# Expert blocks of a mixture-of-experts layer: the product turned round, its weights staged by a copy, the loop written out

## The chip, the cores and the metric

One Trainium2 chip, one core of it. The metric is the device time of one execution in microseconds (us); lower is better.

## The reference

Four layers on x of shape 8 x 256 x 256 (2048 tokens of 256 numbers), all fp32: attention A, a feed-forward layer with routed experts, attention B, and the same feed-forward layer again. Each adds its result to x. The routed part of the feed-forward layer, to which the change belongs:

```python
# E = 32 experts, K = 4 per token, H = 256, I = 128, C = 2 * N // E = 512 slots for each expert
buf = zeros((E, C, H)).at[sorted_eid, pos].set(x[tok], mode='drop')
gu = einsum('ech,ehf->ecf', buf, w13)        # w13: (E, 256, 256)
g, u = split(gu, 2, axis=-1)
act = silu(g) * u
eo = einsum('eci,eih->ech', act, w2)         # w2: (E, 128, 256)
routed = zeros_like(x).at[tok].add(eo[sorted_eid, pos] * weight)
```

## The kernel before

The five engines run their own instruction streams and meet at semaphores; the order on each engine is written out by hand. `build` runs attention A, the experts (`f1`), attention B, the experts again (`f2`) and `combine_and_store`; each of these is a block that all engines leave together. The routing and the shared expert lie inside the attention stages, which scatter the tokens' rows to the DRAM tensor `slots_in`.

`ffn_experts` works through 96 blocks of 128 slots (`BLOCKS`). Two tables in SBUF, made by the routing, say which expert owns block j (`owner`) and where its rows are (`place`). All weights, `w13` and `w2`, stay in SBUF. For a block:

- SP loads its rows [128 slots, 256] from DRAM (`load`, L1602), later stores the result (`store`, L1606);
- PE turns the rows over by two transposes (`turn`, L1627), ACT copies them to SBUF (`move_rows`, L1654);
- PE multiplies (`gate_up`, L1634): the turned rows are the stationary operand, the expert's `w13` the moving one with 256 columns, in two steps over the depth of 256. Gate and up stand side by side, slots on the partitions;
- ACT applies silu to the gate (L1659), DVE multiplies by up (`activate`, L1677);
- PE turns that product over (`turn_act`, L1641), ACT copies it (`move_act`, L1664), PE multiplies by `w2` (`down`, L1645), DVE copies the result out of PSUM (`move_out`, L1682).

In the first 16 blocks DVE also does `relocate` (L1690 to L1695), four small instructions on the slots of one token tile. An fp32 matmul of the program shows as two records of PE, each with its own weight load on PEld; an fp32 transpose as one.

`pipeline` writes the stages with delays 0, 1, 2, 3 behind one another: at step t PE does `turn(t)`, `gate_up(t-1)`, `turn_act(t-2)`, `down(t-3)`. Laps of 8 blocks (`RING`): laps 0 and 1 are written out, laps 2 to 11 are a hardware loop, and the last steps are written out again. At every lap PE and SP read 16 table entries into registers (`load_table`, L1569, L1570), from which the addresses of the weights and rows are formed. On PE this comes ahead of the lap's first `turn`, at t = 0, 8, ..., 96.

Of the kernel before, what the change touches and what calls it, by code (L numbers as in the profile page):

```python
# [11 lines left out]
ALU = mybir.AluOpType  # L12
ACT = mybir.ActivationFunctionType
# [6 lines left out]
P = 128  # L20
B, T, D = 8, 256, 256
NTOK = B * T
TILES = NTOK // P
KD = D // P
# [7 lines left out]
RING = 8  # L32
# [76 lines left out]


def pipeline(eng, n, stages, ring, at_lap=None):


    depth = max(d for d, _ in stages)

    def emit(t):
        if at_lap and t % ring == 0:
            at_lap(t // ring)
        for d, body in stages:
            if 0 <= t - d < n:  # L120
                body(t - d, (t - d) % ring, (t - d) // ring)

    first = -(-(depth + ring) // ring)
    last = n // ring
    for t in range(min(first, last) * ring):
        emit(t)
    if last > first:
        with eng.Fori(first, last) as lap:
            if at_lap:
                at_lap(lap)  # L130
            for u in range(ring):
                for d, body in stages:
                    off = u - d
                    body(lap * ring + off, off % ring, lap + off // ring)
    for t in range(max(first, last) * ring, n + depth):
        emit(t)
# [916 lines left out]
class BWeights:  # L1053
# [513 lines left out]
def load_table(eng, table, registers, lap, largest):  # L1567

    eng.load(registers, table[0:1, bass.ds(lap * RING, TABLE_PAD + RING)])  # L1569
    return [eng.snap(r, min_val=0, max_val=largest) for r in registers]  # L1570


def ffn_experts(nc, g, tag, load_next, wait_next):

    with ExitStack() as ctx:  # L1575
        m = Memory(nc, ctx, tag + "_experts")
        rows, rows_t = m.sb("rows", [P, RING, D]), m.sb("rows_t", [P, 4, KD, P])
        silu = m.sb("silu", [P, 4, INNER])
        act, act_t, res = m.sb("act", [P, 4, INNER]), m.sb("act_t", [P, 4, P]), m.sb("res", [P, RING, D])
# [5 lines left out]
        silu_ready, act_ready, act_turned, act_t_ready = m.sem("silu_ready"), m.sem("act_ready"), m.sem("act_turned"), m.sem("act_t_ready")  # L1585
# [6 lines left out]
        @block.sync  # L1592
        def _(sp):
            registers = [sp.alloc_register(f"{tag}_place{n}") for n in range(TABLE_PAD + RING)]
            place = []

            def next_places(lap):
                place[:] = load_table(sp, g.place, registers, lap, E * CAP // P)

            def load(j, s, lap):  # L1600
                wait(sp, turned, j - RING + 1)
                sp.dma_start(rows[:, s], g.slots_in[bass.ds(place[TABLE_PAD + s] * P, P), :]).then_inc(loads[s], 16)  # L1602

            def store(j, s, lap):
                sp.wait_ge(res_ready, j + 1)
                sp.dma_start(g.results[bass.ds(j * P, P), :], res[:, s]).then_inc(stores[s], 16)  # L1606

            pipeline(sp, BLOCKS, [(7, store), (0, load)], RING, next_places)
            for s in range(RING):
                sp.wait_ge(stores[s], 16 * (BLOCKS // RING))  # L1610

        @block.tensor
        def _(pe):
            registers = [pe.alloc_register(f"{tag}_owner{n}") for n in range(TABLE_PAD + RING)]
            owner = []

            def next_owners(lap):
                owner[:] = load_table(pe, g.owner, registers, lap, E - 1)

            def owner_of(s, delay):  # L1620
                return owner[TABLE_PAD + s if s < RING - delay else TABLE_PAD + s - RING]

            def turn(j, s, lap):
                pe.wait_ge(loads[s], lap * 16 + 16)
                wait(pe, rows_t_ready, j - 1)
                for k in range(KD):
                    last = nc.tensor.transpose(ps_t[:, s % 2, k * P:(k + 1) * P], rows[:, s, k * P:(k + 1) * P], ident)  # L1627
# [15 lines left out]
            def down(j, s, lap):  # L1643
                pe.wait_ge(act_t_ready, j + 1)
                nc.tensor.matmul(ps_o[:, s % 2, 0:D], act_t[:, s % 4], g.w2[:, bass.ds(owner_of(s, 3), 1), :].rearrange("p o f -> p (o f)"),  # L1645
                                 start=True, stop=True).then_inc(out_ready, 1)

            pipeline(pe, BLOCKS, [(0, turn), (1, gate_up), (2, turn_act), (3, down)], RING, next_owners)
        @block.scalar
        def _(act_e):  # L1650
            def move_rows(j, s, lap):
                act_e.wait_ge(turned, j + 1)
                wait(act_e, gu_ready, j - 3)
                nc.scalar.copy(rows_t[:, s % 4], ps_t[:, s % 2, 0:D].rearrange("p (k t) -> p k t", k=KD)).then_inc(rows_t_ready, 1)  # L1654

            def gate_silu(j, s, lap):
                act_e.wait_ge(gu_ready, j + 1)
                wait(act_e, act_ready, j - 3)
                nc.scalar.activation(silu[:, s % 4], ps_g[:, s % 2, 0:INNER], ACT.Silu).then_inc(silu_ready, 1)  # L1659
# [8 lines left out]
            pipeline(act_e, BLOCKS, [(0, move_rows), (1, gate_silu), (2, move_act)], RING)  # L1668
            if wait_next:
                wait_next(act_e)  # L1670

        @block.vector
        def _(dve):
            def activate(j, s, lap):
                dve.wait_ge(silu_ready, j + 1)
                wait(dve, act_turned, j - 3)
                nc.vector.tensor_tensor(act[:, s % 4], silu[:, s % 4], ps_g[:, s % 2, INNER:2 * INNER], ALU.mult).then_inc(act_ready, 1)  # L1677

            def move_out(j, s, lap):
                dve.wait_ge(out_ready, j + 1)  # L1680
                wait(dve, stores[s], lap * 16)
                nc.vector.tensor_copy(res[:, s], ps_o[:, s % 2, 0:D]).then_inc(res_ready, 1)  # L1682

            def relocate(j, s, lap):


                if not isinstance(j, int) or j >= TILES:
                    return
# [8 lines left out]
                for t in range(j, j + (4 if j == TILES - 1 else 1)):  # L1697
                    for n in (3, 2, 1, 0):
                        if 0 <= t - n < TILES:
                            if n:  # L1700
                                dve.wait_ge(done[n - 1], t - n + 1)
                            else:
                                wait(dve, summed, t - 1)
                            steps[n](t - n)

            pipeline(dve, BLOCKS, [(1, activate), (3, move_out), (0, relocate)], RING)
# [131 lines left out]
```

## Time and profile before

| | us |
|---|---|
| median of 3 runs | 1433.69 (1433.51 to 1436.54) |
| profiled execution | 1441.33 |
| its span, first to last instruction | 1439.6 |
| PE busy | 1105.6 |
| DVE busy | 786.6 |
| ACT busy | 710.2 |
| POOL busy | 580.2 |

The expert stages lie at about 406 to 604 us and 1163 to 1350 us of the span. Busy times are sums over stages that differ, so the rows below are read stage by stage. PE is the matmul engine's array, PEld its weight loads, PEldq and SPq the sequencers of PE and SP, DVE the vector engine, ACT the scalar engine, POOL GpSimd.

### The profile page before, as it was taken

The numbers are of one execution on the slowest core, as the hardware profiler recorded it, in microseconds if no ns is written. First come the engines' busy times: TensorE is split into PE (matmuls) and PEld (weight loads), VectorE is DVE, ScalarE is ACT, GpSimd is POOL, SyncE is SP. The second block draws the span as 40 slices with busy tenths as digits, with TensorE's granted clock in tenths as the row PEclk, the third lists the DMA queues.
The fourth block names the chain that finished last, engine by engine and source line by source line (L and its number), as shares of the span: only waits on it lengthen the run. The fifth ranks groups of instructions, "written<-read, shape, count | busy, mean of one in ns | idle before, by whom it ended". The sixth has DMA issues, their size and how long they took to land. (4 is left out here: it accounts for less than half of the span.)

```text
span 1439.6 us, 24183 instructions
## 1 busy us (share of the span) xinstructions
PE 1105.6 (77%) x6220; PEld 779.4 (54%) x6221; DVE 786.6 (55%) x2332; ACT 710.2 (49%) x2083; POOL 580.2 (40%) x709
## 2 busy tenths in 40 slices
PE   3577999998429989858989898888999359898300
PEld 2334555553227777635766666666777247777300
DVE  4455888873415333356677676776665344333333
ACT  3045777766214444336776767676677124444100
POOL 3023466667500000145555756665456310000376
PEclk8679999999659999969999999999999679999755
DMA  3766444522354444311001100110000234444344
GB/s 109 240 196 202 126 145 145 150 67 83 137 153 151 138 145 139 109 50 30 19 15 31 40 31 31 41 34 30 8 23 31 95 96 143 142 142 146 105 121 120
DMA packets 121039, 142.47 MB, mean 99 GB/s; under 512 B 14512, under 2 KB 110640, under 8 KB 119792
## 3 DMA queue, kind: packets, MB, share of 16 engines
q1 hardware_dynamic: 78192, 77.99, 18.3%
q0 software_dynamic: 12288, 33.57, 7.4%
q10 hardware_dynamic: 30464, 29.79, 6.5%
q8 instruction: 42, 0.69, 0.2%
q14 instruction: 53, 0.43, 0.1%
HBM read 76.02 MB, written 65.14 MB: 98 GB/s over the span
## 5 line engine op out<-in xcount | busy, mean ns | idle before, releaser
L1634 PE MATMUL f_experts_ps_g<-g_w,f_experts_rows_t 128*128 x768 | 203.4, 388 | 8.8 <-ACT f_experts_rows_t L1654 6.7
L1227 POOL TENSOR_SCALAR g_w<-g_w,b_share 128x256 f32<-128x256 f32 x128 | 137.8, 1076 | 119.7 <-DVE b_share L1495 117.3
L1677 DVE TENSOR_TENSOR f_experts_act<-f_experts_silu,f_experts_ps_g 128x128 f32<-128x128 f32 x192 | 55.3, 288 | 229.4 <-ACT f_experts_silu L1659 229.4
L974 DVE TENSOR_REDUCE a_row_max<-a_ps_m 128x2 bf16<-128x512 f32 (+1 forms) x192 | 129.6, 683 | 61.9 <-PE a_ps_m L747 60.5
L1220 POOL DMA_INDIRECT b_got<-results,g_slot_out x64 | 70.4, 1100 | 221.0 <-ACT b_weights_q_scale L1106 207.8
L1362 ACT ACTIVATE g_w<-b_ps_s,b_peak 128x256 f32<-128x256 f32 x256 | 119.5, 474 | 77.2 <-DVE b_peak L1502 76.9
L875 ACT ACTIVATE a_probs<-a_ps_s 128x512 f32<-128x512 f32 x192 | 113.9, 603 | 88.3 <-PE a_ps_s L715 87.9
L1728 POOL DMA_INDIRECT store_got<-results,g_slot_out x64 | 63.9, 999 | 212.1 <-PEq L1746 192.9
L1654 ACT COPY f_experts_rows_t<-f_experts_ps_t 128x256 f32<-128x256 f32 x192 | 71.4, 373 | 149.6 <-PE f_experts_ps_t L1627 115.6
L1634 PEld LDWEIGHTS f_experts_ps_g<-g_w,f_experts_rows_t 128*128 128x128 f32 x768 | 133.4, 194 | 21.7 <-issue 10.4
L1264 PE MATMUL b_ps_s<-b_k_t,b_weights_q_t 128*128 128x256 f32 x512 | 136.0, 389 | 1.2 <-ACT g_w L1362 1.2
L682 POOL TENSOR_SCALAR_AFFINE_SELECT a_probs<-a_probs 128x512 f32<-128x512 f32 x128 | 85.6, 676 | 114.3 <-ACT a_probs L875 113.7
L1627 PE MATMUL f_experts_ps_t<-g_consts,f_experts_rows 128*128 128x128 f32 x384 | 76.4, 282 | 63.0 <-DMA f_experts_rows<-slots_in 34.3
L1645 PE MATMUL f_experts_ps_o<-g_w,f_experts_act_t 128*128 x384 | 114.9, 381 | 0.0
L1264 PEld LDWEIGHTS b_ps_s<-b_k_t,b_weights_q_t 128*128 128x128 f32 x512 | 93.6, 195 | 22.4 <-issue 10.6
L1502 DVE TENSOR_REDUCE b_peak<-b_ps_s 128x2 f32<-128x512 f32 x128 | 87.7, 685 | 29.2 <-PE b_ps_s L1264 28.9
L1659 ACT ACTIVATE f_experts_silu<-f_experts_ps_g 128x128 f32<-128x128 f32 x192 | 53.2, 277 | 100.5 <-PE f_experts_ps_g L1634 100.5
L1627 PEld LDWEIGHTS f_experts_ps_t<-g_consts,f_experts_rows 128*128 128x128 f32 x384 | 53.1, 144 | 90.5 <-issue 39.9
L745 PE MATMUL a_ps_m<-a_k_t,g_w 72*128 72x128 bf16 (+1 forms) x512 | 79.9, 261 | 23.8 <-DMA g_w<-a_scratch 15.7
L1369 ACT COPY g_w<-b_ps_t 128x512 f32<-128x512 f32 x128 | 74.5, 592 | 42.2 <-PE b_ps_t L1288 42.0
L715 PE MATMUL a_ps_s<-g_w,a_k_t 73*128 73x512 bf16 x192 | 75.9, 398 | 16.5 <-DMA g_w<-a_max_t 14.4
L418 POOL DMA_INDIRECT slots_in<-b_r_xin,b_r_slot_in x64 | 68.1, 1064 | 37.3 <-DVE b_r_slot_in L413 20.4
(293 smaller groups left out, 2430.6 us busy)
## 6 DMA issues: line engine op xcount, KB each, us to landing
f_experts_rows<-slots_in SPq DMA_DIRECT2D x192, 128.0 KB, 2.1
results<-f_experts_res SPq DMA_DIRECT2D x192, 128.0 KB, 1.7
slots_in<-a_zeros ACTq DMA_DIRECT2D x8, 2048.0 KB, 8.7
g_w<-a_scratch SPq DMA_DIRECT2D x48, 192.0 KB
g_w<-in_w ACTq DMA_DIRECT2D x4, 2048.0 KB
g_w<-in_w SPq DMA_DIRECT2D x6, 1024.0 KB, 8.6
a_scratch<-a_parts_t SPq DMA_DIRECT2D x8, 512.0 KB, 3.2
a_k_t<-a_scratch SPq DMA_DIRECT2D x72, 32.0 KB
```

Of the source, the lines that this page charges most:

```text
L682: nc.gpsimd.affine_select(out=probs[:, v % PROBS], in_=probs[:, v % PROBS], compare_op=ALU.is_ge, fill=0.0, base=0, pattern=[[0, REP], [1, ...
L715: nc.tensor.matmul(ps_s[:, u % 2], k_t[0:KROWS + 1, b % K_RING, group, s_blk * P:(s_blk + 1) * P], q_t[0:KROWS + 1, b % 2, group * REP:(gr ...
L745: nc.tensor.matmul(bank[:, r], q_t[0:KROWS, b % 2, first + r, c * P:(c + 1) * P], k_t[0:KROWS, b % K_RING, group, 0:(c + 1) * P], start=(r ...
L875: nc.scalar.activation(probs[:, v % PROBS].rearrange("p r t -> p (r t)"), ps_s[:, v % 2], ACT.Exp, scale=float(DA) ** -0.5).then_inc(p_rea ...
L974: nc.vector.tensor_reduce(row_max[:, c, first:first + reps], ps_m[:, n % 2].rearrange("p (r s) -> p r s", s=(c + 1) * P), AX.X, ALU.max).t ...
L1227: nc.gpsimd.tensor_scalar(probs[:, n % PROBS, 0], probs[:, n % PROBS, 0], share[:, n % SMALL, 0:1], None, ALU.mult).then_inc(p_scaled, 1)
L1264: last = nc.tensor.matmul(ps_s[:, n % 2, c * T:(c + 1) * T], q_t[:, at(b, h), c], k_t[:, b % 2].rearrange("p c s -> p (c s)"), start=True, ...
L1362: last = nc.scalar.activation(probs[:, n % PROBS, c], ps_s[:, n % 2, c * T:(c + 1) * T], ACT.Exp, bias=peak[:, n % SMALL, c:c + 1], accum_ ...
L1502: nc.vector.tensor_reduce(peak[:, n % SMALL], ps_s[:, n % 2].rearrange("p (c s) -> p c s", c=2), AX.X, ALU.max, negate=True).then_inc(peak ...
L1627: last = nc.tensor.transpose(ps_t[:, s % 2, k * P:(k + 1) * P], rows[:, s, k * P:(k + 1) * P], ident)
L1634: last = nc.tensor.matmul(ps_g[:, s % 2, 0:2 * INNER], rows_t[:, s % 4, k], g.w13[:, bass.ds(owner_of(s, 1), 1), k, :].rearrange("p o f -> ...
L1645: nc.tensor.matmul(ps_o[:, s % 2, 0:D], act_t[:, s % 4], g.w2[:, bass.ds(owner_of(s, 3), 1), :].rearrange("p o f -> p (o f)"), start=True, ...
```

## The change

`ffn_experts` alone is changed. (1) `gate_up` takes the weights as the stationary operand and the turned rows as the moving one, 128 columns; gate and up are separate halves, so there are four matmuls for a block instead of two. The result comes out with the inner dimension on the partitions, as `down` needs it: `turn_act` and `move_act` are gone. (2) The weights come from `stage`, three buffers of [128, 512] fp32, which DVE fills by one copy for each block from the owner's `w13`; `gate_up` waits for it, and the copy waits until `gate_up` of three blocks before is done. (3) No hardware loop: every step is written out. The table is read 8 entries at a time into one of two register sets, by SP, PE and now DVE; on PE behind the lap's first `turn` instead of ahead of it, 12 times instead of 13. (4) Delays are 0, 1, 2 (down); SP issues `load(t)` ahead of `store(t-7)`.

```diff
@@ tensor
-            def gate_up(j, s, lap):
+            def gate_up(j):
                 pe.wait_ge(rows_t_ready, j + 1)
+                pe.wait_ge(staged, j + 1)
                 wait(pe, act_ready, j - 1)
-                for k in range(KD):
-                    last = nc.tensor.matmul(ps_g[:, s % 2, 0:2 * INNER], rows_t[:, s % 4, k],
-                                            g.w13[:, bass.ds(owner_of(s, 1), 1), k, :].rearrange("p o f -> p (o f)"), start=(k == 0), stop=(k == KD - 1))
+                for half in range(2):
+                    for k in range(KD):
+                        last = nc.tensor.matmul(ps_g[:, j % 2, half * P:(half + 1) * P],
+                                                stage[:, j % STAGES, k, half * INNER:(half + 1) * INNER],
+                                                rows_t[:, j % DEEP, k], start=(k == 0), stop=(k == KD - 1))
                 last.then_inc(gu_ready, 1)
-            def turn_act(j, s, lap):
-                pe.wait_ge(act_ready, j + 1)
-                wait(pe, res_ready, j - 1)
-                nc.tensor.transpose(ps_o[:, s % 2, D:D + P], act[:, s % 4], ident).then_inc(act_turned, 1)
...
-            pipeline(pe, BLOCKS, [(0, turn), (1, gate_up), (2, turn_act), (3, down)], RING, next_owners)
+            for t in range(BLOCKS + 2):
+                if t < BLOCKS:
+                    turn(t)
+                    if t % RING == 0:
+                        owners[t // RING] = table_lap(pe, g.owner, registers, t // RING, E - 1)
+                if 0 <= t - 1 < BLOCKS:
+                    gate_up(t - 1)
+                if t >= 2:
+                    down(t - 2)
@@ scalar
-            def move_act(j, s, lap):
-                act_e.wait_ge(act_turned, j + 1)
-                wait(act_e, out_ready, j - 3)
-                nc.scalar.copy(act_t[:, s % 4], ps_o[:, s % 2, D:D + P]).then_inc(act_t_ready, 1)
@@ vector
+            def stage_weights(j, owner):
+                wait(dve, gu_ready, j - STAGES + 1)
+                nc.vector.tensor_copy(stage[:, j % STAGES].rearrange("p k f -> p (k f)"),
+                                      g.w13[:, bass.ds(owner, 1)].rearrange("p o k f -> p (o k f)")).then_inc(staged, 1)
...
-            pipeline(dve, BLOCKS, [(1, activate), (3, move_out), (0, relocate)], RING)
+            for t in range(-1, BLOCKS + 2):
+                if t + 1 < BLOCKS:
+                    if (t + 1) % RING == 0:
+                        held = table_lap(dve, g.owner, registers, (t + 1) // RING, E - 1)
+                    stage_weights(t + 1, held[(t + 1) % RING])
+                if 0 <= t - 1 < BLOCKS:
+                    activate(t - 1)
+                if t >= 2:
+                    move_out(t - 2)
+                if 0 <= t < TILES + 3:
+                    relocate(t)
```

## Rows read from the trace of the kernel before

**Rows 1.** Table by stretch: us; busy (instructions) of PE, PEld, DVE, ACT, POOL; clock, DMA, GB/s.

```profile
464.00:582.00 118.00, 106.41 (x578) 87.59 (x577) 42.04 (x128) 51.58 (x192) 0.00 (x0) 1.00 0.46 142
1194.50:1340.00 145.50, 130.87 (x711) 107.69 (x710) 53.60 (x169) 63.62 (x237) 0.00 (x0) 1.00 0.46 143
```

**Rows 2.** Timeline of one steady block: start, length in us, engine, line, tile, count [idle before].

```profile
460.96 0.27 PE L1641 MATMUL f_experts_ps_o<-g_consts,f_experts_act 128*128 128x128 f32 x1
461.07 0.60 PE L1645 MATMUL f_experts_ps_o<-g_w,f_experts_act_t 128*128 x2
...
461.47 0.29 DVE L1677 TENSOR_TENSOR f_experts_act<-f_experts_silu,f_experts_ps_g 128x128 f32<-128x128 f32 x1 [0.97 <-ACT f_experts_silu L1659]
461.51 0.38 PE L1627 MATMUL f_experts_ps_t<-g_consts,f_experts_rows 128*128 128x128 f32 x2
...
461.73 1.03 PE L1634 MATMUL f_experts_ps_g<-g_w,f_experts_rows_t 128*128 x4
...
462.59 0.27 PE L1641 MATMUL f_experts_ps_o<-g_consts,f_experts_act 128*128 128x128 f32 x1
```

**Rows 3.** Timeline: first and last L1641 matmul of each expert stage, 96 of them each, same columns.

```profile
427.25 0.42 PE L1641 MATMUL f_experts_ps_o<-g_consts,f_experts_act 128*128 128x128 f32 x1
...
600.94 0.30 PE L1641 MATMUL f_experts_ps_o<-g_consts,f_experts_act 128*128 128x128 f32 x1 [0.61 <-DVE f_experts_res L1682]
...
1172.27 0.42 PE L1641 MATMUL f_experts_ps_o<-g_consts,f_experts_act 128*128 128x128 f32 x1
...
1346.05 0.30 PE L1641 MATMUL f_experts_ps_o<-g_consts,f_experts_act 128*128 128x128 f32 x1 [0.61 <-DVE f_experts_res L1682]
```

**Rows 4.** Timeline: L1641 on either side of a lap boundary written out, second stage.

```profile
1180.25 0.27 PE L1641 MATMUL f_experts_ps_o<-g_consts,f_experts_act 128*128 128x128 f32 x1
...
1183.01 0.27 PE L1641 MATMUL f_experts_ps_o<-g_consts,f_experts_act 128*128 128x128 f32 x1
```

**Rows 5.** Register loads, L1569 and L1570: durations ns min/median/max, first and last start.

```profile
L1569 PEldq TENSOR_LOAD <-g_owner x26: 1108/1328/1387, 406.5 to 1342.1; - x26
L1569 SPq TENSOR_LOAD <-g_place x24: 968/972/1173, 406.4 to 1323.4; - x24
...
L1570 PEldq FUSED_REGOPS  x26: 80/180/180, 407.9 to 1343.4; - x26
```

**Rows 6.** Timeline of PE: twelve short fp32 transposes behind one another, first and next.

```profile
1060.30 0.60 PE L1288 MATMUL b_ps_t<-g_consts,g_w 128*128 128x128 f32 x4
...
1061.61 0.60 PE L1264 MATMUL b_ps_s<-b_k_t,b_weights_q_t 128*128 128x256 f32 x2
```

**Rows 7.** Durations of L1634's own weight loads (ns min/median/max, first and last start).

```profile
L1634 PEld LDWEIGHTS f_experts_ps_g<-g_w,f_experts_rows_t x768: 186/190/337, 423.2 to 1344.3; 128*128 128x128 f32 x192
```

**Rows 8.** DVE groups by form (mean ns of one), and L1456's own durations.

```profile
L1502 DVE TENSOR_REDUCE b_peak<-b_ps_s 128x2 f32<-128x512 f32 x128 | 87.7, 685 | 29.2 <-PE b_ps_s L1264 28.9
L1497 DVE TENSOR_SCALAR g_w<-g_w,b_share 128x256 f32<-128x256 f32 x128 | 45.8, 358 | 4.5
...
L1450 DVE TENSOR_SCALAR b_veps<-b_mv 128x1 f32<-128x1 f32 x16 | 2.5, 154 | 0.6
...
L1456 DVE TENSOR_SCALAR b_xn<-g_x,b_mv,b_rstd x16: 394/406/567, 621.7 to 991.9; 128x256 f32<-128x256 f32 x16
```

**Rows 9.** Timeline of DVE within the first 16 blocks, second stage.

```profile
1185.99 0.28 DVE L1692 TENSOR_TENSOR f_experts_hot<-f_experts_hot,g_shift 128x128 f32<-128x128 f32 x1
1186.19 0.28 DVE L1690 TENSOR_TENSOR f_experts_hot<-g_consts,g_first 128x128 f32<-128x128 f32 x1
1186.78 0.29 DVE L1677 TENSOR_TENSOR f_experts_act<-f_experts_silu,f_experts_ps_g 128x128 f32<-128x128 f32 x1 [0.30 <-ACT f_experts_silu L1659]
```

**Rows 10.** Timeline of the second stage's ends: PE's first gate_up, last gate_up, last copy.

```profile
1168.27 2.07 PE L1634 MATMUL f_experts_ps_g<-g_w,f_experts_rows_t 128*128 x4
...
1343.77 1.13 PE L1634 MATMUL f_experts_ps_g<-g_w,f_experts_rows_t 128*128 x4 [1.08 <-DVE f_experts_act L1677]
...
1347.53 0.42 DVE L1682 COPY f_experts_res<-f_experts_ps_o 128x256 f32<-128x256 f32 x1 [0.20 <-PE f_experts_ps_o L1645]
```

More of the change, by code:

```diff
@@ L108, in then @@
         self.eng.wait_ge(self.sem, self.i * self.per + self.k)
[L111 to L136, printed above, removed]
 class Memory:
@@ L1593, in _, with load @@
         def _(sp):
[L1594 to L1600, printed above, removed]
+            registers = [[sp.alloc_register(f"{tag}_place{n}_{r}") for r in range(RING)] for n in range(2)]
+            def load(j, place):
                 wait(sp, turned, j - RING + 1)
-                sp.dma_start(rows[:, s], g.slots_in[bass.ds(place[TABLE_PAD + s] * P, P), :]).then_inc(loads[s], 16)
@@ L1604, in store @@
-            def store(j, s, lap):
+                sp.dma_start(rows[:, j % RING], g.slots_in[bass.ds(place * P, P), :]).then_inc(loads[j % RING], 16)
+            def store(j):
                 sp.wait_ge(res_ready, j + 1)
-                sp.dma_start(g.results[bass.ds(j * P, P), :], res[:, s]).then_inc(stores[s], 16)
-            pipeline(sp, BLOCKS, [(7, store), (0, load)], RING, next_places)
+                sp.dma_start(g.results[j * P:(j + 1) * P, :], res[:, j % RING]).then_inc(stores[j % RING], 16)
@@ L1609, in _ @@
+            for t in range(BLOCKS + RING - 1):
+                if t < BLOCKS:
+                    if t % RING == 0:
+                        places = table_lap(sp, g.place, registers, t // RING, E * CAP // P)
+                    load(t, places[t % RING])
+                if t >= RING - 1:
+                    store(t - RING + 1)
             for s in range(RING):
-                sp.wait_ge(stores[s], 16 * (BLOCKS // RING))
+                sp.wait_ge(stores[s], 16 * LAPS)
         @block.tensor
@@ L1613, in _ @@
         def _(pe):
[L1614 to L1624, printed above, removed]
+            registers = [[pe.alloc_register(f"{tag}_owner{n}_{r}") for r in range(RING)] for n in range(2)]
@@ L1625, in turn, with owner_of @@
+            owners = {}
+            def owner_of(j):
+                return owners[j // RING][j % RING]
+            def turn(j):
+                pe.wait_ge(loads[j % RING], 16 * (j // RING + 1))
                 wait(pe, rows_t_ready, j - 1)
                 for k in range(KD):
-                    last = nc.tensor.transpose(ps_t[:, s % 2, k * P:(k + 1) * P], rows[:, s, k * P:(k + 1) * P], ident)
+                    last = nc.tensor.transpose(ps_t[:, j % 2, k * P:(k + 1) * P], rows[:, j % RING, k * P:(k + 1) * P], ident)
@@ L1649, in _, with move_rows @@
         @block.scalar
         def _(act_e):
-            def move_rows(j, s, lap):
+            def move_rows(j):
                 act_e.wait_ge(turned, j + 1)
-                wait(act_e, gu_ready, j - 3)
-                nc.scalar.copy(rows_t[:, s % 4], ps_t[:, s % 2, 0:D].rearrange("p (k t) -> p k t", k=KD)).then_inc(rows_t_ready, 1)
-            def gate_silu(j, s, lap):
+                wait(act_e, gu_ready, j - DEEP + 1)
+                nc.scalar.copy(rows_t[:, j % DEEP], ps_t[:, j % 2, 0:D].rearrange("p (k t) -> p k t", k=KD)).then_inc(rows_t_ready, 1)
@@ L1673, in _, with activate, move_out, relocate @@
         def _(dve):
-            def activate(j, s, lap):
+            registers = [[dve.alloc_register(f"{tag}_staged{n}_{r}") for r in range(RING)] for n in range(2)]
+            def stage_weights(j, owner):
+                wait(dve, gu_ready, j - STAGES + 1)
+                nc.vector.tensor_copy(stage[:, j % STAGES].rearrange("p k f -> p (k f)"),
+                                      g.w13[:, bass.ds(owner, 1)].rearrange("p o k f -> p (o k f)")).then_inc(staged, 1)
+            def activate(j):
                 dve.wait_ge(silu_ready, j + 1)
-                wait(dve, act_turned, j - 3)
-                nc.vector.tensor_tensor(act[:, s % 4], silu[:, s % 4], ps_g[:, s % 2, INNER:2 * INNER], ALU.mult).then_inc(act_ready, 1)
-            def move_out(j, s, lap):
+                wait(dve, out_ready, j - DEEP + 1)
+                nc.vector.tensor_tensor(act_t[:, j % DEEP], silu[:, j % DEEP], ps_g[:, j % 2, P:2 * P], ALU.mult).then_inc(act_ready, 1)
+            def move_out(j):
                 dve.wait_ge(out_ready, j + 1)
[L1681 to L1688, printed above, removed]
+                wait(dve, stores[j % RING], 16 * (j // RING))
+                nc.vector.tensor_copy(res[:, j % RING], ps_o[:, j % 2, 0:D]).then_inc(res_ready, 1)
+            def relocate(j):
                 wide = [P, TOPK, E]
@@ L1696, in relocate @@
                 done = (found, shifted, summed)
[L1697 to L1704, printed above, removed]
-            pipeline(dve, BLOCKS, [(1, activate), (3, move_out), (0, relocate)], RING)
+                for n in (3, 2, 1, 0):
+                    if 0 <= j - n < TILES:
+                        if n:
+                            dve.wait_ge(done[n - 1], j - n + 1)
+                        else:
+                            wait(dve, summed, j - 1)
+                        steps[n](j - n)
+            for t in range(-1, BLOCKS + 2):
[9 more added lines that the diff above has]
+                    relocate(t)
             dve.wait_ge(relocated, TILES)
```

34 lines of the change are left out of this document (21 added, 13 removed).

## The prediction

> **What bounds the kernel now.** I read the table by stretch first: over 118 us and 145.5 us in the middle of the two expert stages PE is busy for 106.4 and 130.9 us (90%), at full clock; DVE is busy for 36%, ACT for 44%, the DMA share is 0.46 [rows 1]. So the experts run at PE's pace, and what is taken from PE there is taken from the time.
>
> Then the timeline of one block. L1641 starts at 460.96 and again at 462.59: 1.63 us, all of it PE's: 0.11 for the transpose of the product, 0.44 for `down`, 0.22 for `turn`, 0.86 for the four records of `gate_up` [rows 2]. DVE's multiply had 0.97 us of idle time before it, so DVE is not late.
>
> Third, the first and last L1641 of each stage: 173.69 us apart in the first, 173.78 in the second, with 95 intervals [rows 3]. 95 x 1.63 = 154.9, so 18.8 and 18.9 us are something else: the 12 lap boundaries, 1.57 us each. The boundary that is written out costs 2.76 - 1.63 = 1.13 [rows 4]; ten others have the hardware loop's branch as well. The cause is the register load, 1.33 us on PE's sequencer, then 0.18 us of register work (0.97 on SP) [rows 5]: PE works off what was queued, about 0.6 us, and stands.
>
> **The change part by part.**
>
> *The transpose of the product goes.* 192 blocks x 0.11 = -21.1 us, as PE sets the pace.
>
> *`gate_up` turned round.* 4 fp32 matmuls of 128 columns are 8 records and 8 weight loads, against 4 and 4 of 256 columns. By columns it is the same: 4 x 0.215 = 8 x 0.1075 = 0.86. The question is whether a load each 0.11 us keeps up. The trace has twelve 128-column records in a row, each with its own load, from 1060.30 to 1061.61: 0.109 each [rows 6]. These are transposes, whose loads are recorded shorter; L1634's take 190 ns [rows 7]. But two of L1645's recorded loads already start 0.11 apart, as its first matmul starts 0.11 behind L1641's [rows 2]. Bounds: 0.109 a record (no cost) and 0.190 (nothing of a load overlaps the next). I take 0.109, where the nearest row is. Cost 0; the block becomes 1.63 - 0.11 = 1.52.
>
> The Trainium skill (TensorE: Matmul & The Clock Gate, LDWEIGHTS) has a load take its columns over 1.2 GHz, 107 ns for 128, whatever moves behind it. The row's 0.109 agrees. Load and stream would be equal with nothing to spare; the sum by it is the one here.
>
> *ACT.* The copy L1664 goes. ACT was idle for over half of both stretches [rows 1]: 0.
>
> *Lap boundaries.* The branch goes; the load is of 8 registers, not 16, and stands behind `turn` instead of ahead of it. Where the boundary is written out, load, register work and first weight load are 1.33 + 0.18 + 0.2 = 1.71, of which 0.6 is covered (1.71 - 1.13). Now: 0.09 less of register work, 0.1 more for `gate_up`'s third wait, and queued ahead are `down` and `turn` (0.66) instead of `down` and the transpose (0.55), so about 1.1 a boundary. Bounds: 1.45 (only `turn` queued) and 0.4 (the load halves with its registers; the trace has none of 8). Behind the load on PE are `gate_up`, `down` and the next `turn`, and for them wait ACT and DVE. There are 11 exposed boundaries for each stage: 12.1 us. At t = 0 PE now loads behind `turn(0)`: in the first stage the wait for ACT hides it, in the second `gate_up(0)`, which began at 1168.27 [rows 10], starts some 0.9 later. The thirteenth load, ahead of the last `gate_up`, is gone. -18.8 - 18.9 + 24.2 + 0.9 = -12.6 us. SP's load is shorter than PE's and its rows are fetched 7 blocks ahead; `load(t)` now in front of `store(t-7)` moves no wait onto PE: 0.
>
> *The tail.* From the last `gate_up` (1343.77) to the end of the last copy (1347.53 + 0.42) are 4.18 us [rows 10]: then SP's store, and the next stage. Without transpose and copy: `gate_up` 1.13 [rows 10], silu and multiply 2 x 0.29 (silu put at the multiply's row), `down` 0.60, copy 0.42 [rows 2, 10], and 0.15 between them (an estimate): 2.88. 0.22 of the difference stands under the transposes: 1.08 for each stage, -2.2 us.
>
> *The staging copy on DVE.* 128 x 512 fp32, SBUF to SBUF; no row has it. L1497 takes 0.358 for 256 elements with one pointer scalar; L1456 with two takes 0.394 at least, so I put a pointer at 0.036; an instruction of one element takes 0.154 [rows 8]. 0.154 + 2 x (0.322 - 0.154) = 0.49. Bounds: 0.35 (the row of half the width) and 0.69 (L1502, 512 elements from PSUM). In a plain block DVE does 0.29 + 0.42 + 0.49 = 1.20 of 1.52, and staging is a block ahead of the multiply: hidden. If it weren't, all of it would be PE's wait. Its register load (12 a stage, up to 1.4 us) falls on a boundary where PE stands too: 0.
>
> In the first steps, with `relocate`, DVE has no such room. Before, it idled for 0.30 of 1.63, and an instruction of 0.28 starts 0.20 behind the last [rows 9], so it fills 1.25. With the copy, 0.41 by the same overlap, 1.66 against PE's 1.52. Over 19 steps 0.14 x 19 = 2.7, less the 0.7 by which the multiply may be late (PE asks for it 1.52 behind its `gate_up`, silu and multiply need 0.8): +2.0 for each stage, +4.0 us. Late next is then the multiply, and `down` waits for it. Behind the copy's wait for `gu_ready` stand `activate` and `move_out`; it asks for a `gate_up` two steps old and is free.
>
> Sum: -21.1 - 12.6 - 2.2 + 4.0 = -31.9 us. The profiled execution took 1441.3 (its span is 1439.6); that makes 1409.4. The runs' median lies 7.6 lower, at 1433.7: **1402 us**.
>
> **The rivals.**
>
> *A. Weight loads set the pace (slower).* If a load of 0.190 doesn't overlap the next, the 1536 records (8 x 192) cost 0.081 more each: +124 us, 1526. It decides from 31.9 / 1536 = 0.021 on, at 0.130 a record. For it: no row has ordinary fp32 records of 128 columns in series. Against: 0.109 in a row of twelve [rows 6]. The Trainium skill (same page, Back-to-back issue gap) gives 81 ns for each pair of load and 128-column matmul where the matmul alone would take 56; by that ratio, which the twelve don't show, it would be an estimated 0.158 and some +75 us, slower. Chance 0.06.
>
> *B. PE's queue runs dry (it doesn't do what it says).* Twelve pairs of load and matmul, four or five waits and a register sum must be issued in 1.52 us. The twelve in rows 6 had no staging wait between them. If the period stays 1.63, the 21.1 us are lost: 1423. Chance 0.08.
>
> *C. DVE binds.* The copy takes 0.69: 1.86 a step with `relocate`, 0.34 x 19 - 0.7 = 5.8 for each stage, 11.6 instead of 4.0: 1410. Elsewhere 1.40 of 1.52 still fits. Chance 0.10.
>
> *D. The register load goes with the number of registers.* 0.66 instead of 1.33, 23 exposed ones: -15, 1387. Against it: 16 registers take 0.97 on SP and 1.33 on PE, so number is not all. The Trainium skill (Runtime: NRT & Kernel Launch, Instruction fetch mechanics) has about 200 ns a register; for 16 that is 3.2 us, and the rows have 0.97 to 1.39. Chance 0.10.
>
> **How the numbers follow.** Forecast 0.62, with its own range 1394 to 1409; the rest, 0.04, is a clock that falls, or the unrolled code being fetched late. The forecast, C and D hold 0.82: 1386 to 1415, which takes in boundaries of 1.45 us (+8). A measurement of this kernel tells 0.2% (2.9 us) from no change. B and all the others but A are faster by more than that: faster 0.92, within it 0.02, slower 0.06.
>
> **What would show it.** L1641's line is gone; `gate_up` shows 1536 records, 0.11 apart; a plain block 1.52 us; boundaries about 2.6 us between equal instructions; DVE's copy near 0.49; the first 16 blocks at about 1.6; each stage shorter by some 16 us and everything else unchanged. Wrong it would be if `gate_up`'s records were wider than 0.13, or if PE waited for `stage` in plain blocks.

## The result: 1381.6 us, below the range

Measured: 1381.59 us, median of 4 runs (1379.8 to 1386.04), against 1434.03 of the kernel before (4 runs, 1433.51 to 1436.54). The ratio is 0.9636, 95% interval 0.961 to 0.9661: 52.4 us less, where 31.9 were forecast. The profiled execution took 1379.8 us, its span is 1378.1.

The page of the kernel after: the line of the busy times, and three groups (busy us, mean ns of one | idle us before them and what ended it).

```profile
PE 1077.1 (78%) x6796; PEld 792.1 (57%) x6796; DVE 842.3 (61%) x2524; ACT 681.3 (49%) x1891; POOL 581.5 (42%) x709
...
L1614 PE MATMUL f_experts_ps_g<-f_experts_rows_t,f_experts_stage 128*128 128x128 f32 x1536 | 206.5, 278 | 7.5 <-ACT f_experts_rows_t L1640 7.2
L1614 PEld LDWEIGHTS f_experts_ps_g<-f_experts_rows_t,f_experts_stage 128*128 128x128 f32 x1536 | 189.8, 194 | 8.7 <-ACT f_experts_rows_t L1640 7.6
...
L1663 DVE COPY f_experts_stage<-g_w 128x512 f32 x192 | 80.4, 420 | 32.5 <-issue 30.4
```

`gate_up` is now L1614, the staging copy L1663, `down` L1622, `turn` L1605, `activate` L1669. PE is busy for 1077 us, 28.5 less than before, while the time fell by 52: some of the gain is not work that went, but time in which PE stood.

The table by stretch, inside the two stages as in [rows 1], shows it:

```profile
464.00:550.00 86.00, 86.00 (x670) 80.43 (x669) 54.01 (x168) 36.12 (x111) 0.00 (x0) 1.00 0.56 172
1150.00:1280.00 130.00, 129.86 (x1006) 120.96 (x1006) 86.30 (x288) 54.32 (x167) 0.00 (x0) 1.00 0.55 169
```

PE is busy for 86.00 of 86 and 129.86 of 130 us. Before, it was 90%: the missing tenth was the lap boundaries, and in these stretches they cost nothing now.

One steady block, timeline of PE, ACT and DVE, which answers to [rows 2]:

```profile
480.40 0.60 PE L1622 MATMUL f_experts_ps_o<-g_w,f_experts_act_t 128*128 x2
480.60 0.28 ACT L1645 ACTIVATE f_experts_silu<-f_experts_ps_g 128x128 f32<-128x128 f32 x1 [0.52 <-PE f_experts_ps_g L1614]
...
480.83 0.38 PE L1605 MATMUL f_experts_ps_t<-g_consts,f_experts_rows 128*128 128x128 f32 x2
480.91 0.29 DVE L1669 TENSOR_TENSOR f_experts_act_t<-f_experts_silu,f_experts_ps_g 128x128 f32<-128x128 f32 x1 [0.59 <-ACT f_experts_silu L1645]
...
481.05 1.06 PE L1614 MATMUL f_experts_ps_g<-f_experts_rows_t,f_experts_stage 128*128 128x128 f32 x8
481.11 0.42 DVE L1674 COPY f_experts_res<-f_experts_ps_o 128x256 f32<-128x256 f32 x1
...
481.45 0.42 DVE L1663 COPY f_experts_stage<-g_w 128x512 f32 x1
...
481.94 0.60 PE L1622 MATMUL f_experts_ps_o<-g_w,f_experts_act_t 128*128 x2
```

`down` starts at 480.40 and again at 481.94: 1.545 us a block, not the 1.52 of the forecast. `gate_up`'s eight records take 481.94 - 481.05 = 0.89, 0.1115 each; four of 256 columns took 0.866. DVE has its multiply, the result copy and the staging copy (0.42) in the block, and room left.

The lap boundary at t = 56, where PE reads the registers, answers to [rows 4] and [rows 5]: first the two DVE instructions that release PE's last waits ahead of the load, then PE, then the register loads (ns min/median/max, first and last start):

```profile
505.85 0.42 DVE L1674 COPY f_experts_res<-f_experts_ps_o 128x256 f32<-128x256 f32 x1
...
507.19 0.29 DVE L1669 TENSOR_TENSOR f_experts_act_t<-f_experts_silu,f_experts_ps_g 128x128 f32<-128x128 f32 x1 [0.59 <-ACT f_experts_silu L1645]
```

```profile
507.33 1.06 PE L1614 MATMUL f_experts_ps_g<-f_experts_rows_t,f_experts_stage 128*128 128x128 f32 x8
508.22 0.60 PE L1622 MATMUL f_experts_ps_o<-g_w,f_experts_act_t 128*128 x2
508.66 0.38 PE L1605 MATMUL f_experts_ps_t<-g_consts,f_experts_rows 128*128 128x128 f32 x2
508.88 0.39 PE L1614 MATMUL f_experts_ps_g<-f_experts_rows_t,f_experts_stage 128*128 128x128 f32 x2
```

```profile
L1541 PEldq TENSOR_LOAD <-g_owner x1: 592/592/592, 507.8 to 507.8; - x1
```

```profile
L1541 SPq TENSOR_LOAD <-g_place x24: 520/525/720, 405.7 to 1264.5; - x24
L1541 DVEq TENSOR_LOAD <-g_owner x24: 593/598/917, 405.8 to 1269.8; - x24
L1541 PEldq TENSOR_LOAD <-g_owner x24: 587/592/791, 412.9 to 1270.3; - x24
```

The load starts at 507.77 and ends at 508.36; 0.15 of register work and two waits follow. The next instruction behind it, `gate_up`, starts at 508.88, which is 1.55 behind the one before (507.33): no stall. What hides it is the length of the queue: when the load begins, PE still has the rest of one `gate_up`, a `down` and a `turn` to do, until 508.88. That is 1.11 us of lead (how far the queued work of PE reaches beyond the point in time where its sequencer is). The load can't begin before the sequencer has passed the last wait ahead of it. That is `down`'s wait for DVE's multiply, which ended at 507.48; the load followed at 507.77. The wait for a result copy hasn't gone with `turn_act`: it stands in `down` now, and the copy that it asks for (505.85) had ended at 506.27, 1.2 us before that multiply. And a load of 8 registers takes 0.59 on PE, not 1.33 (16 registers, [rows 5]); on SP 0.53 and 0.97.

The ends of the second stage, last `gate_up` and last copy, which answer to [rows 10]:

```profile
1283.52 1.05 PE L1614 MATMUL f_experts_ps_g<-f_experts_rows_t,f_experts_stage 128*128 128x128 f32 x8
...
1286.08 0.42 DVE L1674 COPY f_experts_res<-f_experts_ps_o 128x256 f32<-128x256 f32 x1 [0.54 <-PE f_experts_ps_o L1622]
```

1286.50 - 1283.52 = 2.98, against 4.18.

By stages, in the profiled executions (us; a stage from its first to its last `gate_up`; the tail from there to the end of the last result copy; between the stages, from that end to the second stage's first `turn`; lap excess is what the blocks around laps 1 to 11 take over 88 plain blocks, from the starts of ACT's silu):

| | before | after | difference |
|---|---|---|---|
| plain block | 1.628 | 1.546 | -0.082 |
| first stage | 175.41 | 148.75 | -26.7 |
| second stage | 175.50 | 149.31 | -26.2 |
| tails | 4.17, 4.18 | 2.99, 2.99 | -2.4 |
| lap excess | 17.96, 18.46 | 0.90, 1.06 | -34.5 |
| between the stages (code not changed) | 564.19 | 559.32 | -4.9 |

The stages and tails make -55.2. The last row can't be told from chance: over the ten profiled executions of this study that stretch, whose code is the same in all, took 558.7 to 565.7 us. The medians differ by 52.4, 2.8 less than stages and tails in these two executions; that is within the wander of this stretch, and isn't laid to a cause.

### The profile page after: what moved, and what is told of

It is laid out like the page before. It is cut to its first block and busy times, and to the rows that moved or that the text cites. A ratio compares the mean times of both kernels' runs of the same rounds, so it can differ in the third digit from the quotient of the medians.

```text
span 1378.1 us, 23815 instructions
## 1 busy us (share of the span) xinstructions
PE 1077.1 (78%) x6796; PEld 792.1 (57%) x6796; DVE 842.3 (61%) x2524; ACT 681.3 (49%) x1891; POOL 581.5 (42%) x709
## 5 line engine op out<-in xcount | busy, mean ns | idle before, releaser
L1614 PE MATMUL f_experts_ps_g<-f_experts_rows_t,f_experts_stage 128*128 128x128 f32 x1536 | 206.5, 278 | 7.5 <-ACT f_experts_rows_t L1640 7.2
L1614 PEld LDWEIGHTS f_experts_ps_g<-f_experts_rows_t,f_experts_stage 128*128 128x128 f32 x1536 | 189.8, 194 | 8.7 <-ACT f_experts_rows_t L1640 7.6
L1669 DVE TENSOR_TENSOR f_experts_act_t<-f_experts_silu,f_experts_ps_g 128x128 f32<-128x128 f32 x192 | 55.2, 288 | 104.4 <-ACT f_experts_silu L1645 104.2
L1622 PE MATMUL f_experts_ps_o<-g_w,f_experts_act_t 128*128 x384 | 115.5, 383 | 0.7 <-DVE f_experts_act_t L1669 0.7
L1663 DVE COPY f_experts_stage<-g_w 128x512 f32 x192 | 80.4, 420 | 32.5 <-issue 30.4
L1605 PE MATMUL f_experts_ps_t<-g_consts,f_experts_rows 128*128 128x128 f32 x384 | 75.0, 278 | 31.1 <-DMA f_experts_rows<-slots_in 31.0
L1605 PEld LDWEIGHTS f_experts_ps_t<-g_consts,f_experts_rows 128*128 128x128 f32 x384 | 54.5, 143 | 51.7 <-DMA f_experts_rows<-slots_in 32.9
```

What stands on the lines that cost most here:

```text
L1605: last = nc.tensor.transpose(ps_t[:, j % 2, k * P:(k + 1) * P], rows[:, j % RING, k * P:(k + 1) * P], ident)
L1614: last = nc.tensor.matmul(ps_g[:, j % 2, half * P:(half + 1) * P], stage[:, j % STAGES, k, half * INNER:(half + 1) * INNER], rows_t[:, j % ...
L1622: nc.tensor.matmul(ps_o[:, j % 2, 0:D], act_t[:, j % DEEP], g.w2[:, bass.ds(owner_of(j), 1), :].rearrange("p o f -> p (o f)"), start=True, ...
L1663: nc.vector.tensor_copy(stage[:, j % STAGES].rearrange("p k f -> p (k f)"), g.w13[:, bass.ds(owner, 1)].rearrange("p o k f -> p (o k f)")) ...
```

## The experiments

All ratios are to the kernel before, run beside them (its medians there 1437.3 and 1436.4 us, 7 runs each). The times of the kernel before and of the changed kernel are those of the result, where the kernel before took 1434.03. So 2 to 3 us between times of this table say nothing, and the ratios are what can be compared. Lap excess as above, first and second stage; the 3.47 of half the slots includes blocks at the lower clock.

| kernel | us | ratio, 95% | plain block | lap excess |
|---|---|---|---|---|
| before | 1434.03 | | 1.628 | 17.96, 18.46 |
| before, written out | 1424.59 | 0.992 (0.9904 to 0.9937) | 1.628 | 12.88, 12.92 |
| the same, 8 registers | 1408.21 | 0.9816 (0.9787 to 0.9845) | 1.628 | 4.20, 4.59 |
| the same, four result banks | 1399.62 | 0.9736 (0.9711 to 0.9761) | 1.628 | 0.38, 1.13 |
| **after** | 1381.59 | 0.9636 (0.961 to 0.9661) | 1.546 | 0.90, 1.06 |
| after, load of 16 | 1396.48 | 0.9722 (0.9693 to 0.9752) | 1.546 | 6.95, 6.90 |
| after, load ahead of turn | 1383.75 | 0.9628 (0.96 to 0.9656) | 1.546 | 1.45, 0.95 |
| after, half the slots | 1390.88 | 0.9679 (0.965 to 0.9708) | 1.546 | 3.47, 0.91 |
| after, POOL issues | 1374.33 | 0.9561 (0.9531 to 0.9592) | 1.546 | 0.96, 0.89 |
| the same, early registers | 1373.76 | 0.9565 (0.9547 to 0.9583) | 1.546 | 0.24, 0.16 |

My theory after the result: a boundary costs the load's length, plus some 0.4 us of register work, waits and first weight load, less the lead that PE's sequencer has when the load begins; and the lead is set by the last semaphore that the sequencer had to wait for ahead of the load. The rivals: the hardware loop was the cost, or the load's place.

### The length of the load

```diff
-            registers = [[... for r in range(RING)] for n in range(2)]
+            registers = [[... for r in range(2 * RING)] for n in range(2)]
...
-                        owners[t // RING] = table_lap(pe, ...)
+                        owners[t // RING] = wide_lap(t // RING)   # loads 16, uses the last 8
```

> The changed kernel, but PE's register load at each lap reads 16 registers, of which the last 8 are used, as the load before the change did. Theory (the stall at a lap is the load's length less the lead that PE's sequencer has): a load of 16 takes 1.33 us instead of 0.59, the lead is that of the changed kernel, which a load of 0.59 just uses up; so each lap boundary costs 0.7 us more, some 22 exposed ones: +15 us, about 1397. Rival (the boundary went because the code is written out and the load stands behind the turn; its length doesn't matter): 1382, within 0.2% of the changed kernel.

Measured: 1396.48 us; by the ratios, 0.9722 against 0.9636, that is 12.4 us above the changed kernel, and the intervals don't touch. PE's timeline at one boundary (the load starts at 485.81), and the load's durations:

```profile
486.27 0.60 PE L1626 MATMUL f_experts_ps_o<-g_w,f_experts_act_t 128*128 x2
486.70 0.38 PE L1609 MATMUL f_experts_ps_t<-g_consts,f_experts_rows 128*128 128x128 f32 x2
487.43 0.68 PE L1618 MATMUL f_experts_ps_g<-f_experts_rows_t,f_experts_stage 128*128 128x128 f32 x4 [0.34 <-DVE f_experts_act_t L1673]
```

```profile
L1599 PEldq TENSOR_LOAD <-g_owner x24: 1102/1252/1432, 413.2 to 1286.9; - x24
```

`turn` starts at 486.70 and `gate_up` at 487.43, where 0.22 separates them in a plain block: PE stands for 0.51. The queue is the same as in the changed kernel, only the load is 0.65 longer. Place and writing-out are those of the changed kernel too, so the rival is out.

### The place of the load

```diff
             for t in range(BLOCKS + 2):
                 if t < BLOCKS:
-                    turn(t)
                     if t % RING == 0:
                         owners[t // RING] = table_lap(pe, g.owner, registers, t // RING, E - 1)
+                    turn(t)
```

> The changed kernel, but PE's register load stands ahead of the lap's turn, as it did before the change, instead of between turn and gate_up. Theory (the load is hidden because PE's sequencer may run ahead as far as its waits allow, and the multiply's semaphore comes a good deal before PE is through its queue): the load of 0.59 us plus 0.15 of register work is still nearly covered; with the 0.22 us of turn no longer queued ahead of it, at most 0.2 us a boundary: 1382 to 1387. Rival (the place between turn and gate_up is what removed the stall): the boundary costs again most of the 1.1 us seen before: +20, about 1402.

Measured: 1383.75 us, a ratio whose interval covers that of the changed kernel. Of the 18 boundaries of laps 3 to 11 in both stages six cost something, 0.01 to 0.27 us each (those of laps 1 and 2 are DVE's, below); the first stage is 2.0 us longer, most of it at its start, the second 0.2. The place is worth some 2 us in the trace and nothing that the timing can tell, not the 20 of the rival.

### The kernel before in three steps

The same theory must explain what the boundary cost before. First the hardware loop goes, nothing else:

```diff
-    first = -(-(depth + ring) // ring)
-    last = n // ring
+    first = last = n // ring
```

> The kernel before, with the experts' pipeline written out on every engine instead of a hardware loop; PE's load of 16 registers and everything else as before. Theory (each boundary costs what the one that was already written out costs, 1.13 us, as load and register work outlast PE's lead by that much): 24 boundaries of 1.13 instead of 37.7 us in all, about -11, some 1423; boundaries stay near 1.1. Rival (writing out alone takes the stall, or most of it, away): -25 or more, 1408 or less. Rival 2 (written-out code is fetched late and costs more than the loop's branch): 1434 or above.

Measured: 1424.59 us, -11.8. Most boundaries of laps 2 to 11 now cost 1.1 us, as the written-out one did in [rows 4]; in the loop it was 1.7. So the loop's share is 0.6 a lap and the rest isn't the loop's.

Then 8 registers instead of 16, two sets, no thirteenth load; the load stays ahead of `turn`:

```diff
-            registers = [pe.alloc_register(f"{tag}_owner{n}") for n in range(TABLE_PAD + RING)]
+            registers = [[... for r in range(RING)] for n in range(2)]
...
-                owner[:] = load_table(pe, g.owner, registers, lap, E - 1)
+                if lap < BLOCKS // RING:
+                    pe.load(registers[lap % 2], g.owner[0:1, TABLE_PAD + lap * RING:TABLE_PAD + (lap + 1) * RING])
```

> The kernel before, written out, and PE's load reads 8 registers into one of two sets instead of 16; the thirteenth load goes. Its block and the place of the load (ahead of turn) are those of before. Theory (stall = length of load less lead; the load of 8 takes 0.59 us, that of 16 1.33): the boundary costs 1.13 - 0.74 = 0.4 us, 24 of them 9.4 us instead of 27: about 1404. Rival (the lead doesn't matter, a load this short is hidden everywhere): 1395 already here. Rival 2 (the length of the load is not what costs): 1423 as with 16.

Measured: 1408.21 us. A boundary costs 0.35 to 0.4. PE at one of them; the load starts at 488.72:

```profile
488.89 0.27 PE L1642 MATMUL f_experts_ps_o<-g_consts,f_experts_act 128*128 128x128 f32 x1
489.00 0.60 PE L1646 MATMUL f_experts_ps_o<-g_w,f_experts_act_t 128*128 x2
489.68 0.41 PE L1628 MATMUL f_experts_ps_t<-g_consts,f_experts_rows 128*128 128x128 f32 x2
```

PE has the transpose and `down` before it, until 489.43 (its second record starts at 489.215 and 0.216 is the step): a lead of 0.71 us. The next `turn` starts at 489.68, 0.25 late; the remaining 0.1 is lost in the turn and between the first two records of the `gate_up` behind it, which start 0.315 apart instead of 0.216. The sequencer could not be further ahead, as `turn_act` waits for DVE's result copy of two blocks back: that copy ended at 488.43, the semaphore went through at 488.47, the load followed at 488.72.

Last, that wait is made an old one, by four banks for `down`'s result:

```diff
-                wait(pe, res_ready, j - 1)
-                nc.tensor.transpose(ps_o[:, s % 2, D:D + P], act[:, s % 4], ident)
+                wait(pe, res_ready, j - 3)
+                nc.tensor.transpose(ps_o[:, s % 4, D:D + P], act[:, s % 4], ident)
```

> The previous kernel (before, written out, 8 registers) with four banks instead of two for down's result, so that PE's transpose of the product waits for DVE's result copy of four blocks back, not of two. Theory (PE's lead at the lap is set by the last semaphore that it has to wait for, the result copy; with the wait satisfied early the sequencer runs ahead by some 0.5 us more): boundary 0.4 to 0, about 1395. Rival (the lead is set by the depth of PE's queue or by another wait, the multiply's): no change, about 1404.

Measured: 1399.62 us. The same piece of PE's timeline; the load starts at 483.92:

```profile
483.70 1.03 PE L1635 MATMUL f_experts_ps_g<-g_w,f_experts_rows_t 128*128 x4
484.57 0.27 PE L1642 MATMUL f_experts_ps_o<-g_consts,f_experts_act 128*128 128x128 f32 x1
484.68 0.60 PE L1646 MATMUL f_experts_ps_o<-g_w,f_experts_act_t 128*128 x2
485.11 0.38 PE L1628 MATMUL f_experts_ps_t<-g_consts,f_experts_rows 128*128 128x128 f32 x2
485.33 1.03 PE L1635 MATMUL f_experts_ps_g<-g_w,f_experts_rows_t 128*128 x4
```

Nothing stands. When the load starts, most of a `gate_up` (483.70 to 484.57), the transpose and `down` are still ahead of it, until 485.11: 1.19 us of lead, 0.48 more than with two banks, by a change that touches neither the load nor PE's work. The sequencer goes as far ahead as its waits let it. This is the mechanism that the forecast lacked.

### What sets gate_up's pace

```diff
-                        last = nc.tensor.matmul(ps_g[:, j % 2, half * P:(half + 1) * P],
+                        last = nc.tensor.matmul(ps_g[:, j % 2, half * P:half * P + P // 2],
...
-                                                rows_t[:, j % DEEP, k], ...
+                                                rows_t[:, j % DEEP, k, 0:P // 2], ...
```

> The changed kernel, but gate_up streams 64 of the 128 columns behind each weight load; silu and multiply read these 64 twice, so that their work is the same (left out: the products of half of each block's slots). Theory (the weight load of 128 columns sets the pace, 0.11 us a record): PE's records stay 0.11 us apart, the block stays 1.545 us, the time about 1381. Rival (the stream of 128 fp32 columns sets the pace and the load hides under it): 8 records at half of 0.11 are 0.45 us less a block, until DVE binds at about 1.25: some 0.3 x 192 = 57 us less, about 1325.

Measured: 1390.88 us. Two blocks of PE's timeline:

```profile
481.74 1.00 PE L1615 MATMUL f_experts_ps_g<-f_experts_rows_t,f_experts_stage 128*128 128x64 f32 x8
482.58 0.65 PE L1623 MATMUL f_experts_ps_o<-g_w,f_experts_act_t 128*128 x2
...
483.28 0.89 PE L1615 MATMUL f_experts_ps_g<-f_experts_rows_t,f_experts_stage 128*128 128x64 f32 x7
```

The eight records of 64 columns start at 481.74 and the next at 483.28: 1.54, as with 128 columns; the plain block is 1.546 in both. So the columns don't set the pace: the 64 that went were free. What is left is the weight load, or that PE can't issue a load and a matmul more often. Against the second stands a row of attention A in the changed kernel's trace, eight bf16 transposes, each with its own load of 128 columns; the last record's length is 0.219, so the eight start (0.62 - 0.219) / 7 = 0.057 apart:

```profile
31.78 0.62 PE L746 MATMUL a_ps_w<-a_ident_b,a_parts 128*128 128x128 bf16 x8 [1.33 <-POOL a_parts L647]
```

Pairs can be issued that fast, at least in bf16, so the fp32 weight load is what is left at 0.1115. That is argued and not shown, as no run varies the load itself. The Trainium skill (TensorE: Matmul & The Clock Gate, LDWEIGHTS) puts a load at its columns over 1.2 GHz, 107 ns for 128. The fp32 records at a granted clock of 1.00 come near it, with 0.1115; the bf16 transposes, at 0.057, and the fp32 records at a granted clock of 0.50, at 0.213, don't follow it, and there the measurement decides.

That the time is longer, by 9 us (6 by the ratios, whose intervals overlap), was expected by neither theory. The table by stretch, for this kernel and then for the changed one, has it:

```profile
430.00:436.00 6.00, 6.00 (x26) 5.43 (x26) 3.39 (x16) 1.30 (x5) 0.00 (x0) 0.50 0.27 87
436.00:444.00 8.00, 8.00 (x34) 7.33 (x34) 4.64 (x20) 1.95 (x6) 0.00 (x0) 0.50 0.28 94
444.00:450.00 6.00, 6.00 (x49) 5.51 (x47) 5.69 (x27) 2.32 (x7) 0.00 (x0) 0.98 0.39 120
```

```profile
430.00:436.00 6.00, 6.00 (x47) 5.50 (x46) 5.37 (x25) 2.43 (x8) 0.00 (x0) 1.00 0.51 161
```

At the start of the first stage the granted clock stays at 0.50, the 1.2 GHz level, until 444 us, though PE is busy; blocks take 2.99 us for that long. The changed kernel is at 1.00 from 426 us on. The stage is 7.1 us longer for it and the second 1.3. In the other nine profiles the clock rises within 3 to 6.2 us of the first `gate_up`, in both stages. Of PE's instructions only the columns behind each load differ from the changed kernel; how the one leads to the other is open.

### The start of the first stage, and DVE's register loads

In the changed kernel PE stands 7.20 us before the first `gate_up`. Timelines of ACT's queue and of PE:

```profile
408.07 6.62 ACTq L1049 DMA_DIRECT2D b_weights_q_norm<-in_b_q_a_norm_w  x1
...
415.43 5.13 ACTq L1049 DMA_DIRECT2D b_weights_w_a<-in_b_w_a  x1
...
421.39 0.65 ACT L1640 COPY f_experts_rows_t<-f_experts_ps_t 128x256 f32<-128x256 f32 x2 [32.99 <-issue]
```

```profile
421.82 2.08 PE L1614 MATMUL f_experts_ps_g<-f_experts_rows_t,f_experts_stage 128*128 128x128 f32 x8 [7.20 <-ACT f_experts_rows_t L1640]
```

ACT's first copy of the rows (421.39) comes behind eight DMA issues for attention B, of which two take 6.62 and 5.13 us.

```diff
-            if load_next:
-                load_next(nc.scalar)
...
+        if load_next:
+            @block.gpsimd
+            def _(pool):
+                load_next(nc.gpsimd)
```

> The changed kernel, but the loads for the next stage, which ACT issues at the start of the first expert stage ahead of its first copy, are issued by POOL. Theory (PE stands some 7 us at the start of the first expert stage because ACT's first copy of the rows waits behind ACT's DMA issues, which is also why the later start of the second stage cost and gained nothing there): the first gate_up follows the first turn by 1.3 us instead of 8.9, -7 to -8 us, about 1374. Rival (the first rows or the first staged weights are late as well, or the loads issued by POOL come later and the next stage waits for them): no change, 1382.

Measured: 1374.33 us. The first `gate_up` of the stage:

```profile
411.07 0.69 PE L1605 MATMUL f_experts_ps_t<-g_consts,f_experts_rows 128*128 128x128 f32 x2 [17.26 <-DMA f_experts_rows<-slots_in]
...
412.85 1.91 PE L1614 MATMUL f_experts_ps_g<-f_experts_rows_t,f_experts_stage 128*128 128x128 f32 x8
```

1.78 behind the first `turn`, not 8.94: 7.2 us, and the median is 7.3 lower (10.8 by the ratios). Stages and tails are otherwise within 0.8 us of what they were.

Two late stretches of each stage remained, in the changed kernel +0.2 around t = 8 and +0.6 around t = 16 (+0.77 and +0.19 in the first stage of the run with POOL's issue), and were laid to DVE. Its timeline in the changed kernel around t = 16 of the second stage (the idle time ahead of the copy at 1159.86 is the register load):

```profile
1156.07 0.43 DVE L1663 COPY f_experts_stage<-g_w 128x512 f32 x1
...
1157.60 0.43 DVE L1663 COPY f_experts_stage<-g_w 128x512 f32 x1
...
1158.93 0.30 DVE L1680 TENSOR_TENSOR f_experts_hot<-g_consts,g_first 128x128 f32<-128x128 f32 x1
1159.86 0.43 DVE L1663 COPY f_experts_stage<-g_w 128x512 f32 x1 [0.63 <-issue]
1160.20 0.28 DVE L1669 TENSOR_TENSOR f_experts_act_t<-f_experts_silu,f_experts_ps_g 128x128 f32<-128x128 f32 x1
```

From the copy at 1156.07 to that at 1157.60 DVE takes 1.53 us a step while it relocates, with every instruction behind the next, against PE's 1.546. It has 0.01 us a step to make good what a register load of 0.60 costs it.

```diff
+            early = [dve.alloc_register(f"{tag}_early{r}") for r in range(2 * RING)]
...
+                    if t == -1:   # laps 0, 1 and 2 are read here
...
-                        held = table_lap(dve, ...)
+                        held = second if lap == 1 else third if lap == 2 else table_lap(dve, ...)
```

> The changed kernel with the loads for the next stage issued by POOL, and DVE reads the registers of laps 0, 1 and 2 at the start, so that no register load stands in the steps in which it relocates. Theory (the two late blocks in each stage, +0.19 at step 8 and +0.62 at step 16, come from DVE's register load on top of the relocations): these blocks fall back to 1.55, -0.8 us a stage, 1.6 in all: about 1373 against 1374 with POOL's issue alone. Rival (they are PE's own load or the relocations alone): they stay at 1.74 and 2.17, no change.

Measured: 1373.76 us; the ratios, 0.9565 and 0.9561, can't tell it from the run before. The trace can: the blocks near t = 8 and t = 16 fall to 1.55 in both stages, and the lap excess from 0.96 and 0.89 to 0.24 and 0.16. The mechanism is shown, the gain is 1.4 us in the trace and too small for the timing. These two kernels are the fastest of the study.

## Why the forecast missed

The direction and PE as the bound were right; the amount was not, and one term made it.

| term | forecast | measured | |
|---|---|---|---|
| transposes | -21.1 | -20.7 | 0.109 x 190 intervals |
| `gate_up` turned round | 0 | +5.1 | 0.893 against 0.866 |
| boundaries and 13th load of before, gone | -37.7 | -39.1 | 36.4 + 2 x 1.34 |
| boundaries of after | +25.1 | +0.4 | |
| DVE with `relocate` | +4.0 | +1.6 | |
| tail | -2.2 | -2.4 | |
| sum | -31.9 | -55.1 | -55.2 by stages |

**Boundaries of after: the step that failed.** The forecast put 1.1 us to each of 22 and 0.9 at the start of f2. In the trace 15 of the 18 of laps 3 to 11 cost nothing, the other three 0.08 to 0.16, and f2's first `gate_up` comes 1.33 behind its first `turn` where it was 1.24. Two inputs of that term were wrong, and its sum as well: with the forecast's own numbers 1.33 + 0.18 + 0.2 - 0.09 + 0.1 - 0.71 is 1.0 a boundary and not 1.1, which is 2 us of the miss. *The load's length*: I took 1.33 for 8 registers, as for 16. It is 0.59. Rival D had the length nearly right, 0.66, and gave 1387, with a chance of 0.10. *The cover*: "of which 0.6 is covered" was read off the kernel before, and I corrected it only by what was queued in the same order, to 0.7. The lead is 1.11, as the wait for a result copy has moved from `turn_act` to `down` and asks there for a copy that is a step older; the last wait ahead of the load is the multiply's. That a wait grows old was not looked at for how far it lets the sequencer go. That such a wait sets the lead is shown on the kernel before (0.71 and 1.19 us with two and four banks); for the changed kernel it is read from the one timeline. The load of 16 in the changed kernel gives back 12.4 us by the ratios, and 12.4 in the lap excess and at f2's start, so of the 24.7 that the term was off about half is the length and the rest the lead and the sum. That split hangs on the order: a boundary can't cost less than nothing, and in the kernel before, the shorter load alone took 17 us and the longer lead then 7 to 9. My lower bound of 0.4 a boundary had the short load with the old lead; with both the cost is nothing, and so the result fell outside the range.

The Trainium skill (Runtime: NRT & Kernel Launch, Instruction fetch mechanics) has about 200 ns for each register read; here 8 take 592 ns and 16 take 1252 to 1328 on PE, 74 to 83 ns each, and the measurement decides. That the time goes with the number the runs bear out; I had argued against it from SP's and PE's different lengths.

**`gate_up`'s records**: the nearest row, transposes at 0.109 [rows 6], was 0.0025 too low, which 1536 records make 3.8 us. The other 1.2 are a sum of the forecast: 8 x 0.109 is 0.872, not the 0.86 of before, and it put that at no cost. The block came out at 1.546. Rivals A and B are out: PE's loads do overlap, and its queue doesn't run dry.

**DVE's copy**: 0.42, where I had 0.49 between 0.35 and 0.69. The Trainium skill (VectorE: DVE Perf Modes, The perf-mode tier table and Why PSUM operands drop a tier) lets an fp32 copy inside SBUF run in a mode of twice the rate, and one from PSUM only at the single rate; the trace agrees, with medians of 418 ns for 512 elements and 418 ns for the 256 of the result copy from PSUM. In the relocating steps DVE needs 1.53 and not 1.66. What cost there, 0.8 a stage, wasn't the copy but the register load, which I had set at nothing because PE would stand at the same time: the cover was the stall that had gone. Rival C is out.

**The rest**: tail, ACT at nothing, SP's order of load and store at nothing, all as forecast.

**Open**: what makes the unchanged stretch between the stages wander by 7 us from one execution to another, why three boundaries cost 0.1 where the others cost nothing, and why the clock rose late with 64 columns.

## What to carry to other kernels

A sequencer's own work, such as a register load, costs only what outlasts its lead, and here the lead was set by the freshest semaphore that it had to wait for ahead of that work. Before costing it, find in the trace when the last wait ahead of it is released and how much work is queued at that moment; then ask of every wait that a change removes or makes older how far the sequencer can now go. When a term rests on a cover and on a duration that no row has, vary both together for the bound, not each by itself.

## What the runs showed of the hardware

- Register loads go nearly with the number of registers: PE 592 ns for 8, 1252 and 1328 (medians of two kernels) for 16; SP 525 and 972; DVE 598 for 8.
- A hardware loop's lap costs 0.6 us more than the same boundary written out (1.7 against 1.1).
- At the clock level of 2.4 GHz, fp32 records of 64 and of 128 columns behind a weight load of 128 are both 0.11 us apart. At the 1.2 GHz level both are 0.213 apart: the pace falls with the granted clock. bf16 transposes with loads of 128 columns are 0.057 apart at 2.4 GHz.
- With 64 columns behind each load the granted clock stayed at the lower level from the stage's first `gate_up` (424.6) to 444, some 19 us; with 128 from 421.8 to 425, some 3. One profile each; what made the difference isn't shown.
